# A second packed tile for odd units, from sources 2304 to 4607

## The chip, the cores and the metric

One core of one Trainium2 chip runs the whole program. The metric is the device time of one execution in microseconds, lower is better. The kernel before takes 3765.67 us (median of 3 runs, 3765.04 to 3770.05).

## The reference

A graph layer on 12500 nodes with 32 features and 412500 edges sorted by target. In short:

```python
h = relu(layernorm(x))
msg = concat([h[dst], h[src] - h[dst]])          # 412500 x 64
m = relu(relu(relu(msg @ W1 + b1) @ W2 + b2) @ W3 + b3) @ W4 + b4
out = x + segment_sum(m, dst) / max(count(dst), 1)
```

W1 is 64x64, W2 64x128, W3 128x64, W4 64x32, all fp32.

## The kernel before, in words

Since `msg @ W1` splits into a part of the target and a part of the source, a first stage computes two tables of 12500 rows: `A_tab` (target part) and `B_tab` (source part, 64 fp32 values a row). The main stage then walks over the edges in 403 **units** of 1024 edges; a unit is two **groups** of 512 edges, and a group is 4 **tiles** of 128 edges. There are 806 groups.

For every group the engines do this:

- **POOL (GpSimd)** gathers the rows of `B_tab` of a tile with one indirect DMA (`gather`, L164), into the buffer `B_g`, which holds 16 groups. It may run up to 16 groups ahead of TensorE, since ACT writes the indices of group g+16 (`ids`) after group g's first product is done.
- **PE (TensorE)**, step g: third layer of group g-2 (`z3`, L762), the sums over targets of group g-3 with one-hot matrices `O` (L771), second layer of group g-1 (L780), the target rows of group g by one-hot products `OT` (L788), and the gathered rows added to them by products with the identity (L795).
- **ACT** applies the first two ReLUs (L828, L833). **DVE (VectorE)** applies the third (`h3`, L976), builds `O` and `OT` (L996, L1003), and adds a unit's sums to the accumulator (`big`, L990).

A part of the source rows is not gathered. The 18 blocks of 128 rows of B for sources 0 to 2303 lie on the chip (`B_l`, in three bf16 parts). In every unit from group `NU` = 48 on, 128 edges whose source is below 2304 are moved into the unit's last tile (tile 3 of its second group); this tile is called packed. For it DVE builds a one-hot matrix `S_oh` of 128 x 18 x 128 (L1008) from the row `low_r`, PE multiplies it with the 18 blocks (L815, into the one buffer `low_ps`), and DVE sums the three parts into `B_g` (L982). Such a unit takes 7 gathers instead of 8.

The order of edges inside a unit is made by DVE during the main stage, in four **rounds** of 101 units each (`pack`, `shift_h`, `shift_l`, L895 to L953). A round is cut into 24 **slots**; DVE runs one slot at the end of its step of a group, in the first round after every group, in the others after every third one: from group 0, 48, 120 and 192 on. The last three slots of a round belong to PE and ACT, which transpose the lists back. The first `ST` = 272 groups are written out one by one, the others are a loop over 16 groups.

Each engine works its instructions in written order. The whole main stage is entered only when a flag, computed on DVE at the end of the first stage (`chk`, L565 to L584), says that every unit has enough such edges; otherwise a slow general path runs.

Of the kernel before, what the change touches and what calls it, by code (L numbers as in the profile page):

```python
# [6 lines left out]
def build(nc, x, src, dst, W1, b1, W2, b2, W3, b3, W4, b4, out):  # L7
# [22 lines left out]

    T = 4
# [12 lines left out]
    NU = 48  # L44
    NU2 = NU // 2
    ST = 272
# [24 lines left out]
    low_tab = dram("low_tab", (UA * LC,), i16)  # L71

    ctx = ExitStack()
    with ctx:
# [26 lines left out]
        HB, HLO = 8, 7  # L101
        down = sb("down", [P, 2 ** HB])
        up = sb("up", [P, LC])
        c_far = sb("c_far", [P, 1])
        c_low = sb("c_low", [P, 1])
# [43 lines left out]
        def fetched(g, u):  # L149

            return T - 1 if u % 2 == 1 and packed(g) else T
# [16 lines left out]
        def gathered(g, u):  # L168

            if isinstance(g, int):  # L170
                return 16 * sum(fetched(f, u) for f in range(u, g + 1, U))
            if u % 2 == 0:
                return (g - u) * (16 * T // U) + 16 * T
            return (g - u) * (16 * (T - 1) // U) + 16 * (T - 1) + 16 * len(range(u, NU, U))

        prep = ExitStack()
        with prep:
# [22 lines left out]
            chk = psb("chk", [QP, 2 + RC])  # L200
# [48 lines left out]
            def _(pool):  # L249

                pad0 = (QP - 1) // 32 * 32
                nc.gpsimd.memset(src_i[pad0:QP, (RC - 1) * S:RL], 0).then_inc(pads_set, 1)
                nc.gpsimd.memset(dst_i[pad0:QP, (RC - 1) * S:RL], PAD_DST).then_inc(pads_set, 1)
                pool.wait_ge(pads_set, 2)
# [7 lines left out]
                nc.gpsimd.memset(c_low[:], float(LN * 64)).then_inc(pool_const, 1)  # L262
# [13 lines left out]
                table(rank_pos[:], [[-1, S]], S)  # L276
                table(down[:], [[-1, 2 ** HB]], 2 ** HB - 1)
                table(up[:], [[1, LC]], S)
                pool.wait_ge(base_ready, 1)
# [9 lines left out]
            def _(sp):  # L289
# [20 lines left out]
                sp.wait_ge(pads_set, 2)  # L310
# [158 lines left out]
            def _(dve):  # L469
# [72 lines left out]
                dve.wait_ge(pool_const, 6)  # L542
# [35 lines left out]
                link(nc.vector.tensor_scalar(chk[:, 0:2], chk[:, 0:2], W / 2, None, ALU.is_ge))  # L578
                link(nc.vector.tensor_scalar(chk[:, 2:2 + RC], chk[:, 2:2 + RC], float(LC), None, ALU.is_lt))
# [7 lines left out]
                dve.wait_ge(pool_const, 6)  # L587
                dve.wait_ge(iota_ready, 6)
# [9 lines left out]
        with nc.If(flag == 0):  # L598
            fast = ExitStack()
            with fast:  # L600
# [8 lines left out]
                low_r = fsb("low_r", [P, RR, LC], i16)  # L609
                O = fsb("O", [P, U, T, W])  # L610
                OT = fsb("OT", [KA, 2, S], bf16)
                S_oh = fsb("S_oh", [P, 2, LB, LC], bf16)
                B_low = fsb("B_low", [P, LB, H1])
                B_l = fsb("B_l", [P, LB, 3, H1], bf16)
# [9 lines left out]
                c_d = fsb("c_d", [QP, S])  # L624
                p_h = fsb("p_h", [QP, S], i32)
                p_l = fsb("p_l", [QP, S], i32)
                rel_e = fsb("rel_e", [QP, S], bf16)
                low_e = fsb("low_e", [QP, LC], i16)
                src_d, rel_d = p_l[:].bitcast(fp32), p_h[:].bitcast(fp32)
                low, cum, mine, rank = c_a, c_b, c_c, c_d  # L630
# [8 lines left out]
                c0 = [0, 2 ** HB, 2 ** HB + LC, 2 ** HB + LC + LB]  # L639
# [18 lines left out]
                def groups(eng, step, first=0, after=0):  # L658

                    for g in range(first, ST):  # L660
                        step(g, g // 2, g % U)
                    with eng.Fori(ST // U, GL) as i:
                        for u in range(U):
                            step(i * U + u, i * UV + u // 2, u)
                    for g in range(GL * U, G + after):
                        step(g, g // 2, g % U)
# [3 lines left out]
                SLOTS = 24  # L670
                ROUND0 = 21
# [3 lines left out]
                def start(r):  # L675
                    return (0, 1) if r == 0 else (NU + (r - 1) * 3 * SLOTS, 3)
# [17 lines left out]
                def lows(n):  # L694

                    return max(0, min(n, UN - 1) - NU2 + 1) if isinstance(n, int) else n - (NU2 - 1)
# [4 lines left out]
                def _(sp):  # L701
                    sp.dma_start(B_low[:], B_tab[0:LN, :].rearrange("(b p) d -> p b d", p=P)).then_inc(blow_in, 16)
# [11 lines left out]
                    def step(g, n, u):  # L714
# [21 lines left out]
                        else:  # L736
# [3 lines left out]
                            if packed(g):  # L740
                                sp.dma_start(low_r[:, s, :], low_tab[bass.ds(n * LC, LC)].partition_broadcast(P)).then_inc(low_in[s], 16)
# [3 lines left out]
                def _(pool):  # L745
                    groups(pool, lambda g, n, u: gather(pool, g, u), first=GP)

                @fblock.tensor
                def _(pe):
# [4 lines left out]
                    def step(g, n, u):  # L754
# [10 lines left out]
                        if live(g - 3):  # L765
# [4 lines left out]
                            for j in range(T):  # L770
                                last = nc.tensor.matmul(seg[k], h3[:, b, j, :], O[:, s, j, :],  # L771
# [11 lines left out]
                        if live(g):  # L783
# [7 lines left out]
                            if h == 1 and packed(g):  # L791
                                pe.wait_ge(low_sum, lows(n))
# [6 lines left out]
                        if t is not None and 0 <= t - ROUND0 < len(ROUNDS):  # L799
                            i = t - ROUND0  # L800
                            pe.wait_ge(conv, 2 * r + 2)
                            unless_zero(pe, back_cp, rounds_copied(g) - COPIES[i])
                            unless_zero(pe, low_sum, lows(n))
                            for k, j in enumerate(range(*ROUNDS[i])):
# [3 lines left out]
                        if h == 1 and packed(g + 1) and live(g + 1):  # L808
                            if isinstance(g, int) and n + 1 == NU2:
                                pe.wait_ge(bl_ready, 1)  # L810
                            pe.wait_ge(oh_ready, lows(n + 1))
                            unless_zero(pe, low_sum, lows(n))
                            pe.wait_ge(back_cp, rounds_copied(g))
# [456 lines left out]
```

## Time and profile before

| | |
|---|---|
| median of 3 runs | 3765.67 us |
| profiled execution | 3762.08 us, span 3760.3 us |
| PE busy | 3202.5 us (85%) |
| DVE busy | 2162.6 us (58%) |
| ACT busy | 1081.2 us (29%) |
| POOL busy | 2808.2 us (75%) |
| mean granted TensorE clock | 0.950 |

PE, DVE, ACT and POOL are the four engines; PEld is the loading of TensorE's weights, which goes on beside the matmuls. Busy time leaves out an engine's waits and the time between its instructions. The granted clock is 1.00 at 2.4 GHz and 0.50 at 1.2 GHz, and a stretch's number is a mean over both.

### The profile page before, as it was taken

What the parts mean: (1) busy time and instruction counts of PE and PEld (TensorE: products, weight loads), DVE (VectorE), ACT (ScalarE), POOL (GpSimd) and SP (SyncE); (2) the same over time, 40 slices, a digit from 0 to 9 for tenths busy, and PEclk for the clock granted to TensorE, in tenths of its full rate; (3) what the DMA queues carried; (4) which work ended last, traced back from release to release, by engine and by line L of the source; (5) the groups of instructions that cost most, each with busy time, mean ns of one, the idle gap of its engine ahead of it and who ended that gap; (6) DMA issues with size and microseconds to landing.
All of it is one profiled execution on the core that took longest, in us unless ns stands there. A gap on an engine that the chain in (4) does not pass through costs nothing. (4 is left out here: it accounts for less than half of the span.)

```text
span 3760.3 us, 93696 instructions
## 1 busy us (share of the span) xinstructions
PE 3202.5 (85%) x31709; PEld 2586.7 (69%) x31709; DVE 2162.6 (58%) x3615; ACT 1081.2 (29%) x2486; POOL 2808.2 (75%) x2882
## 2 busy tenths in 40 slices
PE   3698888888988888888888898888888888888888
PEld 3577677767767777666666777666776666776667
DVE  7655775776677555555555555555555555555552
ACT  3132223222322322222222222222222222222223
POOL 5777777777777777777777777777777777777773
PEclk9998988898899899999999999999999999999996
DMA  6432233233222232323333233333332322233321
GB/s 174 97 69 61 59 65 63 58 61 65 62 60 59 62 66 61 62 62 61 61 62 61 61 63 62 61 61 63 61 61 63 61 61 62 59 63 62 62 61 27
DMA packets 330517, 243.04 MB, mean 65 GB/s; under 512 B 174392, under 2 KB 280813, under 8 KB 330101
## 3 DMA queue, kind: packets, MB, share of 16 engines
q1 hardware_dynamic: 238363, 146.56, 16.7%
q0 software_dynamic: 91104, 93.41, 14.1%
q8 instruction: 101, 1.65, 0.2%
q10 hardware_dynamic: 884, 0.89, 0.1%
q14 instruction: 65, 0.53, 0.0%
HBM read 225.14 MB, written 12.18 MB: 63 GB/s over the span
## 5 line engine op out<-in xcount | busy, mean ns | idle before, releaser
L164 POOL DMA_INDIRECT B_g<-B_tab,idx x2845 | 2785.8, 979 | 873.0 <-issue 811.7
L828 ACT ACTIVATE h<-bank,b2c 128x512 f32<-128x512 f32 x806 | 554.0, 687 | 1968.3 <-PE bank L780 1967.5
L976 DVE TENSOR_TENSOR h<-bank,b_b 128x256 f32<-128x256 f32 x806 | 341.7, 424 | 1303.8 <-PE bank L762 1295.4
L1008 DVE TENSOR_TENSOR S_oh<-low_r,bank 128x2304 bf16<-128x2304 int16 x379 | 965.1, 2546 | 0.0
L762 PE MATMUL bank<-w,h 128*128 128x64 f32 x6448 | 911.8, 287 | 28.8 <-DVE h L976 14.8
L795 PE MATMUL bank<-ident,B_g 128*64 128x128 f32 x6448 | 558.1, 297 | 423.8 <-DMA B_g<-B_tab,idx 422.2
L762 PEld LDWEIGHTS bank<-w,h 128*128 128x128 f32 x6448 | 828.9, 201 | 120.7 <-issue 78.3
L795 PEld LDWEIGHTS bank<-ident,B_g 128*64 128x64 f32 x6448 | 377.0, 145 | 534.8 <-DMA B_g<-B_tab,idx 507.6
L815 PE MATMUL bank<-B_l,S_oh 128*128 128x192 bf16 x6822 | 669.3, 256 | 5.3 <-ACT src_T L860 2.7
L815 PEld LDWEIGHTS bank<-B_l,S_oh 128*128 128x128 bf16 x6822 | 577.7, 102 | 81.6 <-issue 77.1
L780 PE MATMUL bank<-h,w 64*128 64x256 f32 x3224 | 599.9, 450 | 0.6 <-ACT h L833 0.6
L833 ACT ACTIVATE h<-bank,b1c 128x256 f32<-128x256 f32 x806 | 382.4, 474 | 643.4 <-PE bank L795 642.5
L771 PE MATMUL bank<-O,h 128*65 128x42 f32 x6448 | 523.3, 234 | 0.0
L771 PEld LDWEIGHTS bank<-O,h 128*65 128x65 f32 x6448 | 471.2, 146 | 0.0
L788 PEld LDWEIGHTS bank<-OT,A_w 126*64 126x64 bf16 x1612 | 89.6, 108 | 290.7 <-issue 267.5
L780 PEld LDWEIGHTS bank<-h,w 64*128 64x128 f32 x3224 | 255.4, 194 | 42.6 <-ACT h L833 1.0
L996 DVE TENSOR_TENSOR O<-rel_T,iota_w 128x168 f32<-128x168 f32 x806 | 266.6, 331 | 0.5 <-issue 0.4
L788 PE MATMUL bank<-OT,A_w 126*64 126x256 bf16 x1612 | 250.5, 307 | 3.3 <-DVE OT L1003 3.3
L1003 DVE TENSOR_SCALAR OT<-rel_r,w_col 126x1024 bf16<-126x1024 bf16 x403 | 205.0, 509 | 1.7 <-DMA rel_r<-rel_tab 1.5
L990 DVE TENSOR_TENSOR big<-bank,big 65x42 f32 x403 | 79.6, 198 | 191.4 <-PE bank L771 138.3
L156 ACT ACTIVATE idx<-src_T 128x3 int32 (+3 forms) x790 | 154.1, 195 | 0.0
L982 DVE TENSOR_REDUCE B_g<-bank 128x64 f32<-128x192 f32 x379 | 131.8, 348 | 0.0
(133 smaller groups left out, 615.5 us busy)
## 6 DMA issues: line engine op xcount, KB each, us to landing
rel_r<-rel_tab SPq DMA_DIRECT2D x806, 128.0 KB
B_g<-B_tab,idx POOLq DMA_INDIRECT x2845
low_r<-low_tab SPq DMA_DIRECT2D x379, 32.0 KB
A_w<-A_tab SPq DMA_DIRECT2D x403, 15.8 KB
big<-zeros SPq DMA_DIRECT2D x5, 634.8 KB
A_tab<-A_p SPq DMA_DIRECT2D x2, 1008.0 KB
out_dram<-o_sb SPq DMA_DIRECT2D x10, 156.2 KB
big<-in_src SPq DMA_DIRECT2D x4, 384.0 KB
```

The source lines that it names most:

```text
L164: nc.gpsimd.indirect_dma_start(out=B_g[:, u, j, :], out_offset=None, in_=B_tab[:, :], in_offset=bass.IndirectOffsetOnAxis(ap=idx[:, u, j:j ...
L762: last = nc.tensor.matmul(z3[:, j * H3:(j + 1) * H3], h2[:, b, j * P:(j + 1) * P], w3[:], start=(j == 0), stop=(j == T - 1))
L771: last = nc.tensor.matmul(seg[k], h3[:, b, j, :], O[:, s, j, :], start=(b == 0 and j == 0), stop=(b == 1 and j == T - 1))
L780: last = nc.tensor.matmul(z2[:, f, :], w2[rows, :], h1[rows, b, :], start=True, stop=True, tile_position=(f * H1, 0))
L788: nc.tensor.matmul(z1[f * H1:(f + 1) * H1, :], A_w[:, v, :], OT[:, v % 2, h * GE + f * HE:h * GE + (f + 1) * HE], start=True, stop=False, ...
L795: last = nc.tensor.matmul(z1[f * H1:(f + 1) * H1, j * P:(j + 1) * P], B_g[:, u, f * 2 + j, :], ident[:], start=False, stop=(j == 1), tile_ ...
L815: last = nc.tensor.matmul(low_ps, S_oh[:, (v + 1) % 2, k, :], B_l[:, k, :, :].rearrange("p k d -> p (k d)"), start=(k == 0), stop=(k == LB ...
L828: nc.scalar.activation(h2[:, b, :].rearrange("p (f e) -> p f e", f=2), z2, ACT.Relu, bias=b2c[:]).then_inc(h2_ready, 1)
L833: nc.scalar.activation(h1[:, b, :], z1, ACT.Relu, bias=b1c[:]).then_inc(h1_ready, 1)
L976: nc.vector.tensor_tensor(h3[:, b, :, 0:H3], z3.rearrange("p (j d) -> p j d", j=T), b3_b[:].unsqueeze(1).to_broadcast([P, T, H3]), ALU.max ...
L996: nc.vector.tensor_tensor(O[:, s, :, :], rel_G[:, bass.ds(g + 1, 1), :].rearrange("p g j -> p (g j)").unsqueeze(2).to_broadcast([P, T, W]) ...
L1008: nc.vector.tensor_tensor(S_oh[:, w % 2, :, :], low_r[:, w % RR, :].unsqueeze(1).to_broadcast([P, LB, LC]), blk_p.unsqueeze(2).to_broadcas ...
```

## The change

Units with an odd number now pack two tiles. The new one, tile 2 of the unit's second group, holds 128 edges with sources 2304 to 4607, and `B_l` holds 36 blocks. Such a unit takes 6 gathers. Even units stay at 7. The first packed group is `NU` = 52. Each round of sorting moves edges of the second class too: it has 35 slots instead of 24, in every group from 0 on, in every third group from 52 on, in every fourth from 157 and from 297 on. `ST` becomes 448. The buffer `O` holds 8 groups instead of 16, and the first stage checks the second class as well.

```diff
-    NU = 48
+    NU = 52
-    ST = 272
+    ST = 448
-        HB, HLO = 8, 7
+        HB, HLO = 9, 7
...
-            return T - 1 if u % 2 == 1 and packed(g) else T
+            return T - 1 - u // 2 % 2 if u % 2 == 1 and packed(g) else T
...
                 for h in range(RC // 2):
-                    link(nc.vector.tensor_tensor(scr[:].rearrange("q r e -> q (r e)"), src_i[:, 2 * h * S:(2 * h + 2) * S],
-                                                 c_low[0:QP, :].to_broadcast([QP, 2 * S]), ALU.is_lt))
-                    link(nc.vector.tensor_reduce(chk[:, 2 + 2 * h:4 + 2 * h], scr[:], AX.X, ALU.add))
+                    for c in range(2):
+                        link(nc.vector.tensor_scalar(scr[:].rearrange("q r e -> q (r e)"), src_i[:, 2 * h * S:(2 * h + 2) * S],
+                                                     float((c + 1) * LN * 64), None, ALU.is_lt))
+                        link(nc.vector.tensor_reduce(chk[:, 2 + c * RC + 2 * h:4 + c * RC + 2 * h], scr[:], AX.X, ALU.add))
...
-                SLOTS = 24
-                ROUND0 = 21
+                SLOTS = 35
+                ROUND0 = 32
...
-                    return (0, 1) if r == 0 else (NU + (r - 1) * 3 * SLOTS, 3)
+                    return ((0, 1), (NU, 3), (NU + 3 * SLOTS, 4), (NU + 7 * SLOTS, 4))[r]
...
                             if h == 1 and packed(g):
-                                pe.wait_ge(low_sum, lows(n))
+                                pe.wait_ge(low_sum, tiles(n, v, i, 1 + v % 2))
...
                         if h == 1 and packed(g + 1) and live(g + 1):
...
+                            block_products(g, (v + 1) % 2, 0, tiles(n + 1, v + 1, i, 0))
+                        if h == 0 and v % 2 == 1 and packed(g) and live(g):
+                            block_products(g, 2, LB, tiles(n, v, i, 1))
+
+                    def block_products(g, buf, b0, made):
+
+                        pe.wait_ge(oh_ready, made + 1)
+                        unless_zero(pe, low_sum, made)
+                        pe.wait_ge(back_cp, rounds_copied(g))
+                        for k in range(LB):
+                            last = nc.tensor.matmul(low_ps, S_oh[:, buf, k, :], B_l[:, b0 + k, :, :].rearrange("p k d -> p (k d)"),
+                                                    start=(k == 0), stop=(k == LB - 1))
+                        last.then_inc(low_mm, 1)
...
+                            stt(mine_2[:], word[:], top_c[0:QP, r % 2:r % 2 + 1], low[:], ALU.is_lt, ALU.subtract)
+                            running(cum_2[:], mine_2[:])
+                            stt(mine_2[:], cum_2[:], float(LC - 1), mine_2[:], ALU.is_le, ALU.mult)
...
+                        elif t < L0:
+                            shift_h(t - H0)
+                        elif t < L0 + 2 * (HLO + 1):
+                            p, j = ((p_l[:], p_2)[(t - L0) // (HLO + 1)], (t - L0) % (HLO + 1))
+                            for j in range(j, j + 1) if j < HLO else range(HLO, 10):
+                                shift_l(p, j)
...
+                        if h == 1 and v % 2 == 1 and packed(g) and live(g):
+                            dve.wait_ge(low_mm, tiles(n, v, i, 2))
+                            nc.vector.tensor_reduce(B_g[:, u, T - 2, :], low_ps.rearrange("p (k d) -> p d k", k=3), AX.X, ALU.add).then_inc(low_sum, 1)
...
+                        if h == 1 and v % 2 == 0 and packed(g + 1) and live(g + 1):
+                            w = (v + 1) % UV
+                            if not isinstance(g, int) or n + 1 >= NU2 + 2:
+                                dve.wait_ge(low_mm, tiles(n - 1, v - 1, i, 2))
+                            one_hot(2, low_r[:, w % RR, LC:2 * LC])
                         r, t = slot(g)
                         if t is not None:
                             pack(r, t)
```

Four groups, two units, are called a **cycle** below, and its groups A, B (even unit) and C, D (odd unit). On PE the block products (`B_l,S_oh`) stood behind every second group. From before, one such row to the next:

```order
L815 MATMUL bank<-B_l,S_oh 128x192 x18
L762 MATMUL bank<-w,h 128x64 x4
L771 MATMUL bank<-O,h 65x42 x4
L780 MATMUL bank<-h,w 128x256 x2
L788 MATMUL bank<-OT,A_w 64x256 x2
L795 MATMUL bank<-ident,B_g 64x128 x4
L762 MATMUL bank<-w,h 128x64 x4
L771 MATMUL bank<-O,h 65x42 x4
L780 MATMUL bank<-h,w 128x256 x2
L788 MATMUL bank<-OT,A_w 64x256 x2
L795 MATMUL bank<-ident,B_g 64x128 x4
L815 MATMUL bank<-B_l,S_oh 128x192 x18
```

And of the changed kernel, where line numbers are its own, across group C:

```order
L843 MATMUL bank<-B_l,S_oh 128x192 x18
L784 MATMUL bank<-w,h 128x64 x4
L793 MATMUL bank<-O,h 65x42 x4
L802 MATMUL bank<-h,w 128x256 x2
L810 MATMUL bank<-OT,A_w 64x256 x2
L817 MATMUL bank<-ident,B_g 64x128 x4
L843 MATMUL bank<-B_l,S_oh 128x192 x18
```

The products now stand behind B, C and D, and only A has none.

On DVE a slot (here four instructions that shift one list, `c_a`, `c_b`, `p_l`) stands at the end of a group's step. From before, in a unit's first group of the second round, with the next group's `h3` behind it:

```order
L996 TENSOR_TENSOR O<-rel_T,iota_w 128x168
L1008 TENSOR_TENSOR S_oh<-low_r,bank 128x2304
L912 TENSOR_SCALAR c_a<-p_l 101x1024
L913 TENSOR_TENSOR c_b<-c_a,bank 101x16x32
L915 TENSOR_TENSOR c_b<-c_a,bank 101x16x32
L916 COPY_PREDICATED p_l<-c_b,p_l 101x992
L976 TENSOR_TENSOR h3<-bank,b3_b 128x4x64
```

And of the changed kernel, in its third round, in group B, with the first rows of group C behind it (L1048 is the sum of the first packed tile of the odd unit):

```order
L1065 TENSOR_TENSOR O<-rel_T,iota_w 128x168
L1072 TENSOR_SCALAR OT<-rel_r,w_col 126x1024
L1016 TENSOR_TENSOR S_oh<-low_r,bank 128x2304
L931 TENSOR_SCALAR c_a<-p_h 101x1024
L938 TENSOR_TENSOR c_b<-c_a,bank 101x512
L940 TENSOR_TENSOR c_b<-c_a,bank 101x512
L941 COPY_PREDICATED p_h<-c_b,p_h 101x1023
L1042 TENSOR_TENSOR h3<-bank,b3_b 128x4x64
L1048 TENSOR_REDUCE B_g<-bank 128x64
L1065 TENSOR_TENSOR O<-rel_T,iota_w 128x168
L1016 TENSOR_TENSOR S_oh<-low_r,bank 128x2304
```

A one-hot matrix now stands in the steps A, B and C, and in the third and fourth round every slot stands in B, between the second one-hot matrix and the sum L1048 of step C.

## Rows read from the trace of the kernel before

**Rows 1.** The page, costliest groups of instructions.

```profile
L164 POOL DMA_INDIRECT B_g<-B_tab,idx x2845 | 2785.8, 979 | 873.0 <-issue 811.7
...
L795 PE MATMUL bank<-ident,B_g 128*64 128x128 f32 x6448 | 558.1, 297 | 423.8 <-DMA B_g<-B_tab,idx 422.2
...
L815 PE MATMUL bank<-B_l,S_oh 128*128 128x192 bf16 x6822 | 669.3, 256 | 5.3 <-ACT src_T L860 2.7
```

**Rows 2.** Three stretches: length; PE, PEld, DVE, ACT, POOL busy; clock; DMA; GB/s.

```profile
334.00:1314.00 980.00, 860.60 (x8238) 696.96 (x8240) 672.49 (x1083) 276.84 (x654) 754.12 (x742) 0.90 0.30 61
1314.00:2072.00 758.00, 649.04 (x6802) 521.25 (x6799) 411.94 (x698) 219.48 (x524) 573.82 (x605) 1.00 0.31 62
2072.00:3700.00 1628.00, 1407.97 (x14433) 1131.54 (x14432) 871.36 (x1477) 462.45 (x1096) 1229.86 (x1294) 0.97 0.30 61
```

**Rows 3.** Timeline of weight loads without gather waits: start, length, instruction, idle before.

```profile
2138.46 0.97 PEld L762 LDWEIGHTS bank<-w,h 128*128 128x128 f32 x8
...
2141.44 0.97 PEld L762 LDWEIGHTS bank<-w,h 128*128 128x128 f32 x8 [0.36 <-ACT h L828]
...
2143.59 0.47 PEld L795 LDWEIGHTS bank<-ident,B_g 128*64 128x64 f32 x8
2144.23 1.44 PEld L815 LDWEIGHTS bank<-B_l,S_oh 128*128 128x128 bf16 x18 [0.17 <-issue]
2145.65 0.53 PEld L762 LDWEIGHTS bank<-w,h 128*128 128x128 f32 x4
```

**Rows 4.** Timeline of a unit, DVE's steps, and the weight load ahead.

```profile
2503.65 0.97 PEld L762 LDWEIGHTS bank<-w,h 128*128 128x128 f32 x8
...
2504.80 0.42 DVE L976 TENSOR_TENSOR h<-bank,b_b 128x256 f32<-128x256 f32 x1 [3.13 <-PE bank L762]
2505.14 0.35 DVE L982 TENSOR_REDUCE B_g<-bank 128x64 f32<-128x192 f32 x1
...
2505.65 2.55 DVE L1008 TENSOR_TENSOR S_oh<-low_r,bank 128x2304 bf16<-128x2304 int16 x1
...
2509.57 0.20 DVE L990 TENSOR_TENSOR big<-bank,big 65x42 f32 x1 [0.59 <-PE bank L771]
...
2509.97 0.48 DVE L1003 TENSOR_SCALAR OT<-rel_r,w_col 126x1024 bf16<-126x1024 bf16 x1
```

**Rows 5.** Timeline of DVE in the first round: slots, and the first stage's check.

```profile
85.22 2.29 DVE L577 TENSOR_REDUCE chk<-scr 101x2 f32<-101x2048 f32 x1
...
123.69 2.29 DVE L927 TENSOR_TENSOR_SCAN c_b<-ones_f,c_a 101x1024 f32<-101x1024 f32 x1
126.01 1.22 DVE L930 SCALAR_TENSOR_TENSOR c_c<-c_b,c_a 101x1024 f32<-101x1024 f32 x1
...
146.21 0.68 DVE L901 TENSOR_SCALAR c_a<-p_h 101x1024 int32<-101x1024 int32 x1
...
149.61 0.42 DVE L976 TENSOR_TENSOR h<-bank,b_b 128x256 f32<-128x256 f32 x1
```

**Rows 6.** Timeline of PE around its longer waits, rounds of sorting.

```profile
302.18 1.12 PE L795 MATMUL bank<-ident,B_g 128*64 128x128 f32 x8 [3.17 <-DMA B_g<-B_tab,idx]
...
592.78 1.12 PE L795 MATMUL bank<-ident,B_g 128*64 128x128 f32 x8 [2.18 <-DMA B_g<-B_tab,idx]
...
598.94 3.06 PE L815 MATMUL bank<-B_l,S_oh 128*128 128x192 bf16 x18
...
607.66 1.66 PE L815 MATMUL bank<-B_l,S_oh 128*128 128x192 bf16 x18
...
664.90 1.08 PE L762 MATMUL bank<-w,h 128*128 128x64 f32 x8 [2.02 <-DVE h L976]
...
1282.34 1.12 PE L795 MATMUL bank<-ident,B_g 128*64 128x128 f32 x8 [4.46 <-DMA B_g<-B_tab,idx]
```

**Rows 7.** Timeline of PE, third layer of the first groups, first transposes.

```profile
127.06 1.97 PE L762 MATMUL bank<-w,h 128*128 128x64 f32 x8
...
229.25 1.03 PE L806 MATMUL bank<-ident,p_l 101*128 101x101 f32 x5
```

More of the change, by code:

```diff
@@ L692, in rounds_copied, with tiles @@
                                if start(r)[0] + (ROUND0 + i) * start(r)[1] <= g)
-                def lows(n):
-                    return max(0, min(n, UN - 1) - NU2 + 1) if isinstance(n, int) else n - (NU2 - 1)
+                def tiles(n, v, i, more):
+                    if isinstance(n, int):
+                        k = min(n, UN) - NU2
+                        return k + k // 2 + more if k >= 0 else 0
+                    return i * (UV + UV // 2) + (v + v // 2 - NU2 - NU2 // 2 + more)
                 fblock = fast.enter_context(nc.Block())
@@ L712, in _, with step @@
                     sp.wait_ge(base_set, 1)
-                    def step(g, n, u):
+                    def step(g, n, u, i):
                         v, s = u // 2, u // 2 % RR
@@ L745, in _ @@
                 def _(pool):
-                    groups(pool, lambda g, n, u: gather(pool, g, u), first=GP)
+                    groups(pool, lambda g, n, u, i: gather(pool, g, u), first=GP)
                 @fblock.tensor
@@ L752, in _, with step @@
                     pe.wait_ge(fold_done, 1)
-                    def step(g, n, u):
+                    def step(g, n, u, i):
                         h, v = u % 2, u // 2
@@ L799, in step @@
                         if t is not None and 0 <= t - ROUND0 < len(ROUNDS):
-                            i = t - ROUND0
+                            m = t - ROUND0
                             pe.wait_ge(conv, 2 * r + 2)
-                            unless_zero(pe, back_cp, rounds_copied(g) - COPIES[i])
-                            unless_zero(pe, low_sum, lows(n))
-                            for k, j in enumerate(range(*ROUNDS[i])):
+                            unless_zero(pe, back_cp, rounds_copied(g) - COPIES[m])
+                            unless_zero(pe, low_sum, tiles(n, v, i, 1 + h * (v % 2)))
+                            for k, j in enumerate(range(*ROUNDS[m])):
                                 lst, c = (src_d, j) if j < 2 * T - 1 else (rel_d, j - (2 * T - 1))
@@ L809, in step @@
                             if isinstance(g, int) and n + 1 == NU2:
[L810 to L813, printed above, removed]
-                            for k in range(LB):
-                                last = nc.tensor.matmul(low_ps, S_oh[:, (v + 1) % 2, k, :], B_l[:, k, :, :].rearrange("p k d -> p (k d)"),
-                                                        start=(k == 0), stop=(k == LB - 1))
-                            last.then_inc(low_mm, 1)
+                                pe.wait_ge(bl_ready, 2)
+                            block_products(g, (v + 1) % 2, 0, tiles(n + 1, v + 1, i, 0))
[9 more added lines that the diff above has]
+                        last.then_inc(low_mm, 1)
                     groups(pe, step, after=3)
@@ L821, in _, with step @@
                 def _(act):
-                    def step(g, n, u):
+                    def step(g, n, u, i):
                         r, t = slot(g)
@@ new lines, in _, with one_hot, blow @@
+                    BLOWS = (37, 38, 39, 40)
+                    def one_hot(buf, row):
+                        nc.vector.tensor_tensor(S_oh[:, buf, :, :], row.unsqueeze(1).to_broadcast([P, LB, LC]),
+                                                blk_p.unsqueeze(2).to_broadcast([P, LB, LC]), ALU.is_equal).then_inc(oh_ready, 1)
+                    def blow(c, k):
+                        half = slice(c * LB, (c + 1) * LB)
+                        if c == 0 and k == 0:
+                            dve.wait_ge(blow_in, 16)
@@ L968, in step @@
-                    def step(g, n, u):
+                            nc.vector.tensor_copy(B_l[:, half, 0, :], B_low[:, half, :]).then_inc(blow_ch, 1)
+                            dve.wait_ge(blow_ch, 3 * c + 1)
+                            nc.vector.tensor_tensor(B_low[:, half, :], B_low[:, half, :], B_l[:, half, 0, :], ALU.subtract).then_inc(blow_ch, 1)
+                        else:
+                            dve.wait_ge(blow_ch, 3 * c + 2)
+                            nc.vector.tensor_copy(B_l[:, half, 1, :], B_low[:, half, :]).then_inc(blow_ch, 1)
+                            dve.wait_ge(blow_ch, 3 * c + 3)
+                            nc.vector.tensor_tensor(B_l[:, half, 2, :], B_low[:, half, :], B_l[:, half, 1, :], ALU.subtract).then_inc(bl_ready, 1)
@@ L969, in step @@
+                    def step(g, n, u, i):
                         h, v = u % 2, u // 2
```

199 lines of the change are left out of this document (114 added, 85 removed).

## The prediction

> **What bounds the kernel now.** I read the costliest groups first, then the waits, then the stretches, then timelines. The gathers bound it: 2845 of 979 ns each with about 0.3 us of issue between them, and hardly any other wait on POOL, while PE waits 422 us for gathered rows [rows 1]. The stretches give the pace. The 742 gathers of 334 to 1314 us are 212 groups at 3.5 a group, at 1.32 us a gather; the 605 and 1294 gathers behind them are 173 and 370 groups at 1.25 and 1.26 us [rows 2]. So a unit takes 7 x 1.25 = 8.8 us in the calm part, a cycle of two units 17.5, and 4.6 us a group while DVE sorts.
>
> PE has air. Where rows lie ready, a group without block products takes 2141.44 - 2138.46 = 2.98 us and one with them 2145.65 - 2141.44 = 4.21 [rows 3]. DVE is at 54% in the calm stretches and at 69% in the rounds [rows 2].
>
> **What goes.** Gathers: 52 x 4 + 189 x 7 + 188 x 6 = 2659, 186 fewer; at 1.25 us that is 232 us of POOL. The question is what stands next.
>
> **PE's floor.** A cycle becomes 2.98 + 3 x 4.21 = 15.6 us on PE [rows 3], against 13 x 1.25 = 16.2 of gathers. If POOL enters the calm part 16 groups ahead (after the rounds it will, see below), that lead of about 60 us lasts through 92 cycles that each eat 0.6, so there PE sets the pace.
>
> **DVE in a calm cycle.** h3 comes 1.15 us after PE's third layer starts, the sum 0.34 later, the one-hot matrix ends at 4.55; in an odd-numbered group the accumulator step waits until about 2.15 behind the third layer's start, and OT follows 0.40 later and takes 0.42 before the next instruction [rows 4], so with a one-hot matrix behind it such a step ends at 5.5. Put on PE's floor (A starts at 0, B at 2.98, C at 7.2, D at 11.4), DVE ends A at 4.6, B at 8.6, C at 12.0, D at 14.4. PE wants the one-hot matrix of C's products at 10.0, and in D the second sum 2.15 us into its step (2143.59 - 2141.44 [rows 3]), at 13.55; it is there at 13.3. It fits, with a quarter of a microsecond to spare.
>
> **DVE in a cycle with a slot.** A slot of shifting lasts 149.61 - 146.21 = 3.40 us; a scan is 2.29 and a three-operand instruction 1.22 [rows 5]. Slots 0 to 4 are 4.3, 4.8 and three of 3.7, nine and fourteen shifts of 3.4, two ends of 3.8 and one of 2.8: some 108 us in 31 slots, 3.5 each (before, some 67 in 21). In the third and fourth round each slot stands in B. Counted from B's start: the one-hot matrix ends at 5.5, the slot at 9.0, then h3 and the sum of the first packed tile until 9.7. But PE, which in C has finished its identity products at 4.21 + 2.7 = 6.9, may not start C's block products before this sum, as both tiles share one result buffer. It waits 2.8 us. Products 1.4, D 4.2, A 3.0: the cycle closes at 18.4 instead of 15.6. The kernel before shows such a coupling once, in a longer slot: PE waited 2.02 us for h3 [rows 6].
>
> In the second round, slots every three groups fall on A, D, C, B in turn. The same count gives 2.5 (split in a wait ahead of C and one ahead of its products), 0.2, 2.6 and 2.8: 8.1 in 12 groups.
>
> **What a stall does to the clock.** At 592.78 PE had waited 2.18 us, and the next block products took 3.06 us against 1.66 at 607.66 [rows 6]. The stretch 334 to 1314 had a granted clock of 0.90, the calm one behind it 1.00 [rows 2]: 196 us at 1.2 GHz in 29 pieces, 6.8 us each. From 302.18 to 1282.34 there are 15 waits of PE of 1.8 us or more, the first and last in [rows 6], and behind every one of them came the lower rate within 5 us. Of 410 waits between 0.3 and 0.9 us, 4 were. So I take each stall of 2.6 to 2.8 us as one piece of 6.8 us. At the lower rate work takes about 1.75 times as long (a group without products 5.1 instead of 2.98, between the first third layer and the transposes [rows 7], products 3.06 instead of 1.66), so a piece costs 6.8 x 0.43 = 2.9 us where PE is on the path; behind the stall it is, for products, D and A. Bounds: 0 if the pieces come elsewhere, 8.1 (10.8 x 0.75) if PE were at the lower rate for the whole 10.8 us of work it has on the path.
>
> The Trainium skill (TensorE: Matmul & The Clock Gate, "A second HAM failure mode: psum-queue depth-cycling") says that short idle spells between groups of matmuls make the clock swing between half and full and that throughput suffers from it; by the rows above the trace agrees for waits from 1.8 us, and by that rule too each cycle with a stall pays.
>
> **Sum**, in time of PE:
> - To group 52: PE starts at about 123 us now. The check has four pairs of instructions instead of two, at most 2.3 us each [rows 5], and small ones; I take 8 us (bounds 5 to 12). POOL has 14 groups of gathers ahead, so it does not wait. PE then works at the lower rate, 5.07 us a group (21 groups to 229.25 [rows 7]), until the transposes; by its durations, since the clock column reads 1.00 there. These now stand at group 32: 131 + 32 x 5.07 = 293, then 20 groups at 3.0 and the transposes: 355, against 336 now. If the rate rose at group 22 as now, DVE's slots would hold it at some 4.5 a group, 6 us less.
> - Groups 52 to 157: 105 x 3.9 + 7.75 x 8.1 + 7.75 x 2.6 pieces of 2.9 = 410 + 63 + 58 = 531, and 6 for the transposes of a round and ACT's copies (bounds 0 to 10): 537.
> - Groups 157 to 437: 280 x 3.9 = 1092, and 62 slots of 2.8 + 2.9 = 353, and 12: 1457.
> - Groups 437 to 806: 369 x 3.9 = 1439. Without waits the clock should stay up as from 1314 to 2072; I add 15 (bounds 0 to 60, the gathers' own pace, 16.2 a cycle).
> - The end behind 3700: 60.
>
> 355 + 537 + 1457 + 1454 + 60 = 3863, so 3865 for the execution, and since the profiled one was 4 us under the median, 3868. For 52 to 437 the gathers alone need at most 96 x 13 x 1.32 = 1650 us of these 1994, so POOL runs to its limit of 16 groups ahead. Before, these 385 groups took 1736; the calm rest gains 174.
>
> **Rivals.**
> - *The stalls are there, the clock does not follow.* For it: some waits around 1.2 us left the clock alone. Against: 15 of 15. Then 62 + 20 pieces of 2.9 go, 238 us: 3630; with half of them, 3750.
> - *DVE's slots are hidden* and the gathers bound all. For it: DVE's sum in a cycle, 12 + 3.5, is under 15.6. Against: order, since C's sum stands behind the slot. 3766 - 232, plus more collisions of gathers with the longer sorting (1.32 against 1.25 us now [rows 2], some 20 us a round times 0.6): 3580.
> - *The lower rate stays through the rounds*, as it did for the first 100 us with PE busy all the time [rows 7]. Then a cycle is 15.6 x 1.75 = 27 us, DVE is hidden behind it, and 70 cycles of 27 instead of 21 add some 400: above 4200. Against: with block products in the mix every piece in the trace ended within 17 us. A third of it, 4000, is possible.
> - *The flag falls and the general path runs.* The inputs hold at least 154 edges of either class in a full unit where 128 are wanted, so no.
>
> **How the numbers follow.** The forecast 0.66, the clock that does not follow 0.16 (half of that between 3630 and 3750), hidden slots 0.08, the lower rate staying 0.10. 0.2%, 7.5 us, is about what a measurement can tell. Slower gets 0.66, 0.10 and a little of the first rival's upper end, 0.77; same 0.02; faster 0.21. The range goes from 3690, within the first rival, to 3980: pieces of 10 us instead of 6.8 cost 1.4 us more each, 82 of them 115. The forecast's own range is 3790 to 3980.
>
> **What would show it.** In the changed profile from 157 to 437: waits of PE ahead of the block products, released by DVE's sum (L1048), about 2.8 us, 62 of them; a cycle of 21 us; a clock near 0.85. In the last 92 cycles: no waits for gathered rows, a cycle of 15.6 us, clock near 1.0. The first transposes near 293 us. I am wrong if the rounds run at 18.4 us a cycle or less with a clock at 0.90 or above, if PE waits for gathers behind group 437, or if the calm cycles are above 16.2.

## The result

The changed kernel takes 3752.43 us (median, 3738.88 to 3763.61) against 3766.07; the ratio is 0.9965 with a 95% interval of 0.9949 to 0.998. It is faster by a third of a per cent, a small gain, but with an interval that lies below 1. A slower kernel, 3868 us, was forecast.

The page of the kernel after, with its busy times and the rows that answer to [rows 1]:

```profile
PE 3394.3 (90%) x35057; PEld 2879.6 (77%) x35057; DVE 2806.4 (75%) x4215; ACT 1072.3 (29%) x2490; POOL 2689.5 (72%) x2697
...
L169 POOL DMA_INDIRECT B_g<-B_tab,idx x2659 | 2666.7, 1003 | 992.6 <-issue 754.9
...
L843 PE MATMUL bank<-B_l,S_oh 128*128 128x192 bf16 x10170 | 1004.9, 257 | 185.1 <-issue 169.2
...
L817 PE MATMUL bank<-ident,B_g 128*64 128x128 f32 x6448 | 520.6, 285 | 31.1 <-DVE B_g L1051 20.6
```

The gathers are 186 fewer and PE hardly waits for them any more: it is idle for 31 us ahead of the identity products, most of it for DVE, instead of 424. But PE now waits 185 us ahead of the block products, and POOL is idle for 993 us instead of 873.

The stretches of the kernel after (second round of sorting, third and fourth round, and the calm part behind the last slot; columns as in [rows 2]):

```profile
356.00:866.00 510.00, 449.90 (x4574) 379.67 (x4572) 413.28 (x606) 134.75 (x322) 390.16 (x381) 0.92 0.30 61
866.00:2242.00 1376.00, 1208.63 (x12216) 1029.41 (x12211) 1041.88 (x1529) 357.80 (x860) 927.53 (x911) 0.91 0.28 57
2242.00:3697.00 1455.00, 1431.90 (x16010) 1218.78 (x16010) 1102.41 (x1656) 454.91 (x1091) 1103.14 (x1152) 1.00 0.33 67
```

In the calm part PE is busy for 98% and the clock is 1.00: the gathers do not hold it up. In the third and fourth round PE is busy for 88% at 0.91. The start of PE's third layer in the steps of some groups, by the timeline of each kernel, gives the balance:

| step of group | before, us | after, us | forecast, us |
|---|---|---|---|
| 52 | 340 | 356 | 355 |
| 157 | 828 | 866 | 892 |
| 437 | 2077 | 2242 | 2349 |
| 805 | 3695 | 3697 | 3803 |

165 us are lost by group 437, and the calm part gives 163 back. A small difference of two large terms is left.

The wait itself, in PE's timeline of the kernel after, around group C of a cycle with a slot:

```profile
1608.60 0.30 PE L810 MATMUL bank<-OT,A_w 126*64 126x256 bf16 x2
1608.74 0.60 PE L817 MATMUL bank<-ident,B_g 128*64 128x128 f32 x8
1612.05 2.98 PE L843 MATMUL bank<-B_l,S_oh 128*128 128x192 bf16 x18 [2.70 <-issue]
```

and DVE's at the same time:

```profile
1605.02 2.54 DVE L1016 TENSOR_TENSOR S_oh<-low_r,bank 128x2304 bf16<-128x2304 int16 x1
1607.49 1.22 DVE L961 SCALAR_TENSOR_TENSOR c_a<-c_b,rank_pos 101x1024 f32<-101x1024 f32 x1
1608.74 1.23 DVE L961 SCALAR_TENSOR_TENSOR c_a<-c_e,c_a 101x1024 f32<-101x1024 f32 x1
1609.99 1.23 DVE L961 SCALAR_TENSOR_TENSOR c_a<-c_c,c_a 101x1024 f32<-101x1024 f32 x1
1611.26 0.42 DVE L1042 TENSOR_TENSOR h<-bank,b_b 128x256 f32<-128x256 f32 x1
1611.60 0.35 DVE L1048 TENSOR_REDUCE B_g<-bank 128x64 f32<-128x192 f32 x1
```

One-hot matrix (L1016), slot (three L961), h3 (L1042) and sum (L1048) follow one another; the sum ends at 1611.95 and PE's block products start at 1612.05. The profile puts this wait down to no releaser ("issue"); that it is the sum is read from these two times and from the order of the program. The products then take 2.98 us instead of 1.66: they run at the lower rate. The waits of this stretch (engine, line waited for, total, times, longest):

```profile
POOL B_g L169 <- ACT idx L161: 206.4, 127, 4.3
PEld bank L843 <- issue: 200.6, 210, 4.1
PE bank L843 <- issue: 153.7, 62, 3.8
```

There are 62 waits, as many as there are slots in step B, of 2.5 us each. POOL waits for ACT's indices; these are written after PE's first product of a group, so POOL has run up to its limit of 16 groups.

### The profile page after: what moved, and what is told of

Its sections match the earlier page's. It is cut to its first block and busy times, and to the rows that moved or that the text cites. A ratio compares the mean times of both kernels' runs of the same rounds, so it can differ in the third digit from the quotient of the medians.

```text
span 3757.2 us, 99039 instructions
## 1 busy us (share of the span) xinstructions
PE 3394.3 (90%) x35057; PEld 2879.6 (77%) x35057; DVE 2806.4 (75%) x4215; ACT 1072.3 (29%) x2490; POOL 2689.5 (72%) x2697
## 5 line engine op out<-in xcount | busy, mean ns | idle before, releaser
L169 POOL DMA_INDIRECT B_g<-B_tab,idx x2659 | 2666.7, 1003 | 992.6 <-issue 754.9
L1016 DVE TENSOR_TENSOR S_oh<-low_r,bank 128x2304 bf16<-128x2304 int16 x565 | 1438.2, 2545 | 0.0
L843 PE MATMUL bank<-B_l,S_oh 128*128 128x192 bf16 x10170 | 1004.9, 257 | 185.1 <-issue 169.2
L843 PEld LDWEIGHTS bank<-B_l,S_oh 128*128 128x128 bf16 x10170 | 864.2, 102 | 297.2 <-issue 278.7
L784 PE MATMUL bank<-w,h 128*128 128x64 f32 x6448 | 921.5, 290 | 39.1 <-DVE h L1042 12.9
L784 PEld LDWEIGHTS bank<-w,h 128*128 128x128 f32 x6448 | 856.9, 207 | 101.5 <-ACT h L856 75.3
L1042 DVE TENSOR_TENSOR h<-bank,b_b 128x256 f32<-128x256 f32 x806 | 340.0, 422 | 733.9 <-PE bank L784 729.6
L817 PE MATMUL bank<-ident,B_g 128*64 128x128 f32 x6448 | 520.6, 285 | 31.1 <-DVE B_g L1051 20.6
L817 PEld LDWEIGHTS bank<-ident,B_g 128*64 128x64 f32 x6448 | 401.9, 143 | 35.8 <-issue 21.9
L161 ACT ACTIVATE idx<-src_T 128x4 int32<-128x4 int32 (+5 forms) x790 | 153.9, 195 | 0.0
L1048 DVE TENSOR_REDUCE B_g<-bank 128x64 f32<-128x192 f32 x377 | 130.8, 347 | 0.0
## 6 DMA issues: line engine op xcount, KB each, us to landing
A_w<-A_tab SPq DMA_DIRECT2D x403, 15.8 KB
```

The lines of the kernel that those rows point to most:

```text
L169: nc.gpsimd.indirect_dma_start(out=B_g[:, u, j, :], out_offset=None, in_=B_tab[:, :], in_offset=bass.IndirectOffsetOnAxis(ap=idx[:, u, j:j ...
L784: last = nc.tensor.matmul(z3[:, j * H3:(j + 1) * H3], h2[:, b, j * P:(j + 1) * P], w3[:], start=(j == 0), stop=(j == T - 1))
L817: last = nc.tensor.matmul(z1[f * H1:(f + 1) * H1, j * P:(j + 1) * P], B_g[:, u, f * 2 + j, :], ident[:], start=False, stop=(j == 1), tile_ ...
L843: last = nc.tensor.matmul(low_ps, S_oh[:, buf, k, :], B_l[:, b0 + k, :, :].rearrange("p k d -> p (k d)"), start=(k == 0), stop=(k == LB - 1))
L1016: nc.vector.tensor_tensor(S_oh[:, buf, :, :], row.unsqueeze(1).to_broadcast([P, LB, LC]), blk_p.unsqueeze(2).to_broadcast([P, LB, LC]), AL ...
L1042: nc.vector.tensor_tensor(h3[:, b, :, 0:H3], z3.rearrange("p (j d) -> p j d", j=T), b3_b[:].unsqueeze(1).to_broadcast([P, T, H3]), ALU.max ...
```

## The experiments

Ten more kernels were run, each timed against the kernel before on the same chip. All but e3 keep both packed tiles.

| kernel | median, us | ratio to before, interval | third and fourth round, us | clock there |
|---|---|---|---|---|
| after | 3752 | 0.9965 (0.9949 to 0.998) | 1376 | 0.91 |
| e1 slots in D | 3601 | 0.9561 (0.9539 to 0.9582) | 1177 | 0.98 |
| e2 filler in the wait | 3640 | 0.9663 (0.9643 to 0.9682) | 1261 | 1.00 |
| e3 one tile | 3823 | 1.0147 (1.0124 to 1.0169) | 1307 | 0.90 |
| e4 slots in D, second round too | 3598 | 0.955 (0.953 to 0.957) | | |
| e5 to e7 | 3611, 3636, 3630 | 0.9585, 0.9649, 0.9633 | | |
| e8 dense start | 3743 | 0.9934 (0.9914 to 0.9954) | 1369 | 0.91 |
| e9 slots in C | 3744 | 0.9938 (0.9922 to 0.9955) | 1359 | 0.91 |
| e10 slots in A | 3670 | 0.9736 (0.972 to 0.9752) | 1283 | 0.99 |

The lengths are from group 157 to 437 in the profiled execution, the clocks are those of this stretch. The rounds of e4 to e7 begin and end at other groups.

**e1: is it the slot's place?**

```diff
-                    return ((0, 1), (NU, 3), (NU + 3 * SLOTS, 4), (NU + 7 * SLOTS, 4))[r]
+                    return ((0, 1), (NU, 3), (NU + 3 * SLOTS + 2, 4), (NU + 7 * SLOTS + 2, 4))[r]
```

> The changed kernel with its third and fourth round of sorting two groups later, so that every slot stands in step D (behind OT, with no one-hot matrix in that step) instead of in step B. Same instructions, same number of slots. Theory (order): the 62 waits of PE ahead of the odd unit's second block products, 2.4 us each in the changed kernel, and the pieces of lower clock behind them, 2.0 us each, go away; a cycle in these rounds falls from 19.7 us to the gathers' pace of about 17, so 1376 us become 1190 to 1220, and the calm part gives back 20 to 60 us because POOL then no longer has its lead of 16 groups. Total 3560 to 3620. Rival (sum of DVE's work): a slot costs the same wherever it stands, total 3740 to 3760.

Measured: 3601 us, and 1177 us for the stretch. The total lies in the range of the theory, the stretch a little below it. The waits ahead of the block products, 169 us in 69 waits in the whole changed kernel, are down to

```profile
PE bank L843 <- issue: 17.6, 7, 3.1
```

and these seven belong to the second round, whose slots did not move. The shift of the same instructions by two groups is worth 151 us, four per cent. The theory of the order holds; the sum of DVE's work, which is unchanged, is not the cause.

**e2: what part is the clock?**

```diff
+                            if slot(g - 1)[0] is not None and slot(g - 1)[0] >= 2 and slot(g - 1)[1] < ROUND0 - 1:
+                                pe.wait_ge(acc_done, n - 2)
+                                for k in range(24):
+                                    nc.tensor.matmul(bank[(1, 5)[(u - 2) % U // 2 % 2]][:, 256:256 + 3 * H1],
+                                                     B_l[:, k, 0:2, :].rearrange("p k d -> p (k d)"),
+                                                     B_l[:, k, :, :].rearrange("p k d -> p (k d)"), start=True, stop=True)
                             block_products(g, 2, LB, tiles(n, v, i, 1))
```

> The changed kernel, with 24 matmuls on constants (weights 128x128, 192 columns, bf16, result never used) written to a free bank ahead of the odd unit's second block products, only in the 62 cycles where PE waits for DVE's slot; they take about 2.0 us of the 2.4 us wait. Theory (the wait lowers the clock): the granted clock of the third and fourth round rises from 0.90 to 0.97 or more and the time falls by the clock's share, 80 to 124 us, to 3630 to 3675, though PE does more. Rival (the clock falls because PE is given denser work, or for another reason): the clock stays at 0.90 or falls, and the time is 3750 or more, up to 3850 if the filler runs at the lower rate and is longer than the wait.

The block products of e2 in one such cycle, behind the filler (L838):

```profile
1610.29 2.15 PE L838 MATMUL bank<-B_l 128*128 128x192 bf16 x24
1612.72 1.65 PE L849 MATMUL bank<-B_l,S_oh 128*128 128x192 bf16 x18 [0.28 <-issue]
```

The block products still start only 2.4 us behind the end of the identity products, but take 1.65 us, and the stretch's row (it reaches a little beyond group 437) reads a clock of 1.00:

```profile
866.00:2150.00 1284.00, 1244.17 (x13957) 1068.37 (x13953) 1056.63 (x1554) 364.63 (x876) 948.65 (x931) 1.00 0.32 63
```

More work on PE, with nothing done about the wait, takes 112 us off the time. That is the clock's part, 115 us in the stretch (1376 - 1261) or 1.9 us for each of the 62 waits, and it lies in the range of the theory. The rival falls: PE was given more work, and the clock rose.

**e3: what does the longer sorting cost by itself?** Odd units take 7 gathers again, and the second one-hot matrix, its products and its sum are left out.

```diff
-            return T - 1 - u // 2 % 2 if u % 2 == 1 and packed(g) else T
+            return T - 1 if u % 2 == 1 and packed(g) else T
...
-                        if h == 0 and v % 2 == 1 and packed(g) and live(g):
-                            block_products(g, 2, LB, tiles(n, v, i, 1))
...
```

> The changed kernel with its longer rounds of sorting (35 slots, both classes) but without the second packed tile: odd units take 7 gathers as before, and the second one-hot matrix, block products and sum are left out. Theory: sorting alone costs next to nothing, since the gathers bound the kernel again: the changed kernel's 3757 less 231 us that POOL waited for PE, plus 188 gathers of 1.25 us = 3761, and at most 20 more for collisions; 3750 to 3785, clock in the rounds near 0.90. Rival (the longer sorting on DVE is the price by itself): PE waits for DVE in the rounds here too and the time is above 3800.

Measured 3823 us, above the theory's range and inside the rival's, but not by the rival's mechanism. PE waits for gathers, as before, and not for DVE:

```profile
PEld bank L817 <- DMA B_g<-B_tab,idx: 511.2, 497, 4.9
PE bank L817 <- DMA B_g<-B_tab,idx: 429.9, 489, 4.7
```

while the gathers themselves are longer:

```profile
L169 POOL DMA_INDIRECT B_g<-B_tab,idx x2847 | 2854.2, 1003 | 872.2 <-issue 829.5
```

2847 gathers take 2854 us; in [rows 1] 2845 took 2786. These 68 us are as much as the difference of the two profiled executions, 3827.5 against 3760.3. Between 828 and 2077 us, where both sort, a gather takes 1027 ns on average against 972 before; from 2200 to 3690 us, without sorting, 958 against 951. So longer sorting has a price of its own where the gathers bound the kernel: gathers take longer while DVE sorts. The prediction's rival of hidden slots had some 20 x 0.6 us a round for it, 48 in all.

**e4: the second round too.** 33 of its 35 slots in D, the later rounds behind it.

```diff
...
+                TURNS = (list(range(SLOTS)),
+                         sorted(list(range(NU + 3, NU + 3 + 4 * 33, 4)) + [100, 144]),
+                         list(range(187, 187 + 4 * SLOTS, 4)),
+                         list(range(187 + 4 * SLOTS, 187 + 8 * SLOTS, 4)))
...
```

> As e1, and the second round too: 33 of its 35 slots stand in step D (groups 55 to 183), two in step A, then rounds three and four in D from 187 and 327 on; 480 groups are written out. Theory (order): PE never waits long for DVE, the gathers bound the kernel from group 52 on, so the time is the changed kernel's less most of the 231 us that POOL waited: 3525 to 3570. Clock in the rounds 0.90 to 0.95. Rival (sum of DVE's work): 3700 or more.

Measured 3598 us, 28 above the range and no different from e1 (3601). In both, POOL's longest wait ahead of a gather, behind the first one, is 0.3 us. In e4:

```profile
POOL B_g L169 <- issue: 788.3, 2586, 0.3
...
L169 POOL DMA_INDIRECT B_g<-B_tab,idx x2659 | 2684.8, 1010 | 816.7 <-issue 788.3
```

The expectation took POOL's 231 us of waits for ACT off the time. Each of these 192 waits holds the 0.3 us that POOL needs between two gathers anyway, 58 us, and the gathers grew by 18 us: 3757 - 173 + 18 = 3602, the span of e4 is 3600.8. So the gathers bound the kernel again, at 13 in a cycle instead of 14. No other kernel here is faster than e4 and e1. They come near the 3580 us that the prediction gave to its rival of hidden slots: another place in the order hides them.

**e5 to e7: what stretches a gather?** e4 with one more DVE instruction in each D step of the loop, 76 times, result unused:

```diff
+                        if not isinstance(g, int) and h == 1 and v % 2 == 1:
+                            nc.vector.tensor_scalar(field, p_h[:], 1, None, ALU.bitwise_and)
```

In e6 it is `copy_predicated(p_h[:], src_u, rel_u)`, in e7 `scalar_tensor_tensor(out=c_a[:], in0=c_b[:], scalar=1.0, in1=c_c[:], op0=ALU.min, op1=ALU.add)`.

> e4 (all slots where they cost PE nothing, the gathers bound it) with one more instruction of sorting's kind in each of the 76 D steps of the loop, where DVE has time: a TENSOR_SCALAR of 101x1024 int32, SBUF to SBUF, 0.69 us, whose result nobody reads. Theory (collisions): a gather is held for about 0.9 of the time that it overlaps such an instruction, as in e4's trace; 0.69 x 0.76 (POOL's busy share) x 0.9 = 0.47 us each, 36 us in all, 3630 to 3640 against e4's 3598. Rival (the longer gathers of the rounds come from the DMA or from more work on DVE of whatever kind): no more than 10 us.

> As e5, with a COPY_PREDICATED of 101x1024 int32 (mask and source in SBUF, 1.35 us) instead. Theory: held for about 0.36 of the overlap, as in e4's trace: 1.35 x 0.76 x 0.36 = 0.37 us each, 28 us in all, 3620 to 3635. Rival (collisions go with the length of DVE's work): twice e5's loss.

> As e5, with a SCALAR_TENSOR_TENSOR of 101x1024 fp32 with two inputs in SBUF, 1.22 us. The Trainium skill (GPSIMD Engine Reference, Key points) counts instructions with two SBUF inputs among those that contend with GpSimd; by that, a loss between none and all of the overlap: up to 1.22 x 0.76 = 0.93 us each, 70 us. e4's trace has too few of them to say. My value is 0.4 of the overlap like the predicated copy, 28 us: 3625.

The gathers from 2210 to 3500 us (count, busy us, mean ns), in e4:

```profile
L169 POOL DMA_INDIRECT B_g<-B_tab,idx x1022 | 979.6, 958 | 311.6 <-issue 300.6 <-ACT idx L161 11.0
```

in e5, with the added row:

```profile
L169 POOL DMA_INDIRECT B_g<-B_tab,idx x1007 | 983.5, 977 | 307.1 <-issue 294.6 <-ACT idx L161 12.5
...
L1093 DVE TENSOR_SCALAR c_a<-p_h 101x1024 int32<-101x1024 int32 x76 | 52.9, 696 | 0.0
```

in e6:

```profile
L169 POOL DMA_INDIRECT B_g<-B_tab,idx x985 | 989.9, 1005 | 300.3 <-issue 291.7 <-ACT idx L161 8.5
...
L1093 DVE COPY_PREDICATED p_h<-c_c,c_d 101x1024 int32<-101x1024 int32 x76 | 103.2, 1358 | 0.0
```

and in e7:

```profile
L169 POOL DMA_INDIRECT B_g<-B_tab,idx x996 | 987.7, 992 | 303.6 <-issue 289.8 <-ACT idx L161 13.7
...
L1093 DVE SCALAR_TENSOR_TENSOR c_a<-c_b,c_c 101x1024 f32<-101x1024 f32 x76 | 92.5, 1218 | 0.0
```

The medians rose by 13, 38 and 32 us over e4's. Their size is uncertain: the kernel before had a median of 3767 us on e4's chip and of 3772 on that of e5 to e7. The profiled executions give a second reading, since the added instructions stand only behind group 480. From there to group 804, e4 takes 1330 us, and e5, e6 and e7 take 17, 42 and 32 more; their gathers in it take 18, 44 and 32 us more. Ahead of group 480, where the four are the same, the times lie within 6 us. For each us of added DVE work (53, 103 and 92 us in all) the gathers thus grew by some 0.34, 0.42 and 0.34 us, and the medians by 0.24, 0.37 and 0.34. From 2210 to 3500 us the profiles of the four show no wait of PE for DVE.

The collisions are real, and the rival of e5, no more than 10 us, falls. But my shares for the kinds were wrong: the TENSOR_SCALAR, for which I had 0.9 of the overlap from e4's trace, costs 13 to 18 us where 36 were expected, and the other two cost more than the 28 us expected. Such shares, fitted from one trace in which the instructions always follow each other, are not to be trusted. By these readings a loss that goes with the length of DVE's work, the rival of e6, is not excluded. The Trainium skill (GPSIMD Engine Reference, "8. Key points") names DVE instructions with two SBUF inputs, and those in a two-port mode, as the ones that contend with GpSimd; e6 and e7 agree that two inputs contend, with 0.42 and 0.34 by the traces.

**e8: the slow start.** The changed kernel with dense matmuls in groups 3 to 8:

```diff
+                            if isinstance(g, int) and 3 <= g <= 8:
+                                for k in range(4):
+                                    nc.tensor.matmul(bank[6][:, 0:512], OT[:, v % 2, k * P:(k + 1) * P], OT[:, v % 2, 0:512], start=True, stop=True)
```

> The changed kernel, with four bf16 matmuls of 128 columns of weights by 512 columns more in each of groups 3 to 8, ahead of the identity products, result never used; about 0.43 us each at the lower rate. Question: PE is busy without a pause from 135 to 289 us and yet at the lower rate, until the first transposes. Theory (what PE does, not whether it waits, raises the rate there): the rate goes up at group 3 to 8, the third layer takes 1.03 us instead of 1.97 from then on, sorting on DVE then paces the first 31 groups at about 4.5 us, group 52 comes 10 to 25 us earlier and the total falls by as much, 3728 to 3742. Rival (the first 150 us are slow for a reason of the start, such as time since PE's first work): rate and group 52 stay, total 3755 to 3770.

PE in group 3 and 4 of e8, then group 10, two groups after the last dense matmuls, and third layers behind it:

```profile
141.66 1.94 PE L784 MATMUL bank<-w,h 128*128 128x64 f32 x8 [1.93 <-DVE h L1045]
...
145.88 1.82 PE L814 MATMUL bank<-OT 126*128 126x512 bf16 x4
147.64 0.66 PE L820 MATMUL bank<-ident,B_g 128*64 128x128 f32 x8
148.23 1.10 PE L784 MATMUL bank<-w,h 128*128 128x64 f32 x8
...
173.22 1.94 PE L784 MATMUL bank<-w,h 128*128 128x64 f32 x8 [0.60 <-DVE h L1045]
...
178.77 1.08 PE L784 MATMUL bank<-w,h 128*128 128x64 f32 x8 [0.40 <-DVE h L1045]
...
205.30 1.94 PE L784 MATMUL bank<-w,h 128*128 128x64 f32 x8 [1.49 <-DVE h L1045]
...
281.87 1.97 PE L784 MATMUL bank<-w,h 128*128 128x64 f32 x8
```

The rate rose during the first group with dense matmuls. When they had ended and PE had waited for DVE it was back at the lower one (173.22), rose again by 178.77, and fell once more by 205.30. From 210 us on PE worked without such waits and stayed at the lower rate until the transposes. So the dense matmuls raised the rate, but did not keep it up. Group 52 came at 349 us instead of 356, 7 us earlier where 10 to 25 were expected, and the median, 3743, is just above the 3742 of the theory; it is 9 us lower than the changed kernel's, with intervals that overlap. The rival (a slowness of the start as such) falls by the rates in the trace, not by the total.

**e9 and e10: other places for the slots.** They shift the slots of the third and fourth round to C and to A:

```diff
-                    return ((0, 1), (NU, 3), (NU + 3 * SLOTS, 4), (NU + 7 * SLOTS, 4))[r]
+                    return ((0, 1), (NU, 3), (NU + 3 * SLOTS + 1, 4), (NU + 7 * SLOTS + 1, 4))[r]
```

and with `+ 3` instead of `+ 1`.

> The changed kernel with the slots of its third and fourth round in step C instead of B. Then the wait should stand in D, ahead of the identity products (the second tile's sum comes after the slot), some 2.3 to 2.6 us in each of 62 cycles. Theory (what PE does behind the wait sets how long the lower rate lasts: in the kernel before, behind waits ahead of identity products, it lasted 7.1 us on average, in the changed kernel, where dense block products follow, 3.5): about 6 us of lower rate a cycle, 2.6 us lost instead of 1.9, rounds three and four 40 us longer, total 3780 to 3810. Rival (the kind of work behind the wait is without effect): 3745 to 3765.

> The changed kernel with these slots in step A. By the order PE then waits twice in a cycle, ahead of C's third layer for h3 of B and ahead of C's block products, about 1.1 us each, 2.2 in all, instead of once 2.4. Theory (a long wait lowers the clock, short ones do less): the sum of the waits stays, the clock in the rounds rises from 0.91 to 0.94 or more, 50 to 90 us less, total 3670 to 3710. Rival (only the sum of the waits counts): clock 0.91, total 3745 to 3760.

In e9 the wait stands where the order says, ahead of D's identity products:

```profile
PE bank L817 <- DVE B_g L1051: 134.9, 62, 3.5
```

but the time is not longer: 1359 us against 1376, clock 0.91 in both. The 17 us are the shorter waits, 135 us in all against 154. The theory expected 40 us more and falls. The record of the granted clock tells more than the time: in e9 the lower rate follows 38 of the 60 waits of 1.8 us or more, for 6.2 us on average, in the changed kernel 51 of 61 for 5.0. So the pieces did become longer in e9, but fewer, 236 us in all against 253. In e10 there are two waits a cycle, of 1.5 and 1.1 us on average:

```profile
PE bank L843 <- DVE S_oh L1016: 88.5, 59, 1.8
...
PE bank L784 <- DVE h L1042: 69.4, 62, 2.5
```

Together they are 158 us, as much as the 154 in the kernel after. Yet the clock is 0.99 and the stretch 93 us shorter; the total, 3670, is at the lower end of the theory's range. The same idle time in two parts costs next to nothing in clock: 1283 - 1092 - 12 - 158 = 21 us, with the work of PE and the 12 us for copies from the prediction's sum.

## Why the prediction was wrong

- **The waits** came where they were forecast: 62 waits ahead of C's block products, released by the sum L1048, and a lower clock behind most of them. In the calm part there was no wait for gathers and a clock of 1.00, and in the rounds POOL was at its limit of 16 groups. e1 shows that the slots' place is the cause and e2 what share the clock has.
- **To group 52**: 355 us forecast, 356 measured. **Calm part**: 1454 forecast, 1455 measured; this includes luck, as the 15 us for the clock were not needed (it read 1.00), while a cycle took 15.8 us instead of 15.6. **End**: 60 and 60.
- **The step that failed is the price of a slot in B**, 2.8 us of wait and 2.9 us of clock. A cycle of the third and fourth round took 19.7 us at a clock of 0.91, where 21 us and 0.85 were forecast. The wait is 154 / 62 = 2.5 us: in the cycle shown above, counted from B's start at 1602.27, the one-hot matrix ends at 5.3 instead of 5.5 and PE's identity products at 7.1 instead of 6.9. The clock costs 1.9 us: 1376 - 1092 - 12 - 154 = 118 us for 62 slots, and 115 by e2. With 62 x (0.3 + 1.0) = 81 us, this is the miss of the third and fourth round (1457 forecast, 1376 measured).
- The term that was most wrong is **the length of the lower rate**. I gave each of the 62 waits one piece of 6.8 us. By the clock column, read as the prediction read it, 2 x 0.09 x 1376 = 248 us of the stretch were at the lower rate, 4.0 us a wait. What an us of it costs was about right, 118 / 248 = 0.48 where 0.43 was taken. The clock's record in the traces shows both parts: 51 of the 61 waits of 1.8 us or more were followed by the lower rate, not all, and for 5.0 us on average.
- The 6.8 us were also misread. They are the mean of all 29 pieces from 334 to 1314 us of the kernel before. From 302 to 1283 us the trace has 15 pieces behind the 15 long waits, with 9.3 us on average; 15 others follow waits of 0.9 to 1.8 us, of which there are 36, and which the prediction did not count. So what held for the long waits of before was even further from what came. Those reach 4.46 us and come at uneven distances, those of after cluster at 2.3 to 2.7 and come once a cycle. Whether length or spacing makes the pieces shorter stays open. The work behind the wait changes their number and length (e9), but not what they cost in all.
- **Second round**: 537 forecast, 510 measured, the same step. PE's waits for DVE sum to 56 us where 63 were counted, and a clock of 0.92 over 510 us makes 82 us at the lower rate; at 0.48 that is an estimated 39 us where 58 were counted. No experiment was made on this round alone.
- **The balance.** The sum set two terms of some 170 and 280 us against each other, so 108 us too much in one of them turned the sign. Another 10 us of the miss is that the profiled execution of the changed kernel was 7 us above its median, where one about 4 below it was assumed. The rival "the clock does not follow" had 3750 for half of the pieces. The time agrees with it partly by luck: the clock did follow 51 waits, at two thirds of the price, and the waits were shorter too. I gave the whole rival 0.16 and held against it 15 waits of another kind and spacing. The range, 3690 to 3980, held the time, the direction was wrong.
- **Collisions of gathers** did not set the time here, since PE did. In e3, where they do, they cost 68 us, and 48 were counted.

## What to carry to other kernels

When an added load fits an engine's average, look where in the order it stands: the same 62 slots make the kernel 151 us slower in step B than in step D, because two tiles share one result buffer whose release stood behind the slot. (In D they are not free either: a cycle of e1 takes 16.8 us in these rounds and 16.4 behind them.) And when a wait cannot be avoided, try to split it or fill it: one wait of 2.5 us cost 1.9 us more in clock, two waits that together are as long cost 0.3 us, and 24 useless matmuls inside the wait made the kernel 112 us faster. Measure it each time, as short waits are not always harmless: in the kernel before, 15 of 36 waits of 0.9 to 1.8 us were followed by the lower rate; in e10 4 of 107 were.

## What the runs showed of the hardware

- TensorE can be busy almost without a pause and stay at the lower rate: from 135 to 299 us of the changed kernel it was busy for 162 of 164 us, with the main stage's fp32 products of 42 to 256 columns and the bf16 ones of the target rows, while the clock column reads 1.00. Four bf16 matmuls of 512 columns raised the rate within one group (e8). In the changed kernel it rose behind the second batch of transposes, at 301 us. The rate is to be read from durations there (1.97 against 1.03 us for the third layer), not from the column.
- A useless load on TensorE, 24 matmuls in each of 62 waits, raised the granted clock from 0.91 to 1.00 (e2).
- Gathers by GpSimd grow while VectorE works on SBUF: by the traces by 0.34 us for each us of a TENSOR_SCALAR, 0.42 of a predicated copy and 0.34 of a three-operand instruction, by the medians by 0.24, 0.37 and 0.34 (e5 to e7). In the calm part of the kernel before a gather took 950 ns, although the one-hot matrices keep DVE busy for a third of the time.
